# Two graph-network blocks: the node softmax across partitions through TensorE and VectorE instead of GpSimd

## The edit

The column of per-partition maxima is repeated 128 times along the free axis and transposed by TensorE into bank 7 of PSUM, so that every partition holds all 128 values; VectorE then reduces along the free axis, with the sign turned for the maximum. The sum goes the same way. The exponent of the node scores moves ahead of row 0's exponent on ScalarE, and row 0 is finished at the end of row step 0 instead of the start of row step 1. On GpSimd both reductions go; half of the bias constant is added ahead of the loop over adjacency blocks, and the adds to x stand right behind the last normalisation.

```diff
@@ gpsimd
             for g in range(NG):
                 group_rstd(g)
                 load_adj_quarter(0, g)
+            pool.wait_ge(vec_loaded, 64)
+            nc.gpsimd.tensor_scalar(bias_bc[:, :], bias_bc[:, :], 0.5, None, ALU.add).then_inc(xbias_ready, 1)
+            pool.wait_ge(xbias_ready, 1)
             with pool.Fori(1, NG) as b:
...
             for g in range(NG):
                 group_rstd(NG + g)
-            pool.wait_ge(vec_loaded, 64)
-
-            nc.gpsimd.tensor_scalar(bias_bc[:, :], bias_bc[:, :], 0.5, None, ALU.add).then_inc(xbias_ready, 1)
-            pool.wait_ge(vmax_s, 1)
-            nc.gpsimd.partition_all_reduce(v_gmax[:, :], v_max[:, :], P, RED.max).then_inc(vgmax_s, 1)
-            pool.wait_ge(vexp_s, 1)
-            nc.gpsimd.partition_all_reduce(v_gsum[:, :], v_sum[:, :], P, RED.add).then_inc(vgsum_s, 1)
-            pool.wait_ge(xbias_ready, 1)
             pool.wait_ge(z_ready, 2 * NG)
             pool.wait_ge(x1_kept, NG)
@@ scalar
             keep_scores(0, 0)
+            act.wait_ge(vneg_s, 1)
+            nc.scalar.activation(v_exp[:, :], v_sb[:, :], ACT.Exp, bias=v_ngmax[:, 0:1],
+                                 accum_out=v_sum[:, :]).then_inc(vexp_s, 1)
             exp_row(0, 0)
...
-                if i == 0:
-                    act.wait_ge(vneg_s, 1)
-                    nc.scalar.activation(v_exp[:, :], v_sb[:, :], ACT.Exp, bias=v_ngmax[:, 0:1],
-                                         accum_out=v_sum[:, :]).then_inc(vexp_s, 1)
@@ vector
             def node_attention():
 
+                dve.wait_ge(vspread_s, 2)
+                nc.vector.tensor_reduce(v_gsum[:, :], ps[:, 7, P:2 * P], AX.X, ALU.add).then_inc(vgsum_s, 1)
                 dve.wait_ge(vgsum_s, 1)
...
                 s = i % 2
-                if i == 1:
-                    node_attention()
-                    finish_row(0, 0, None)
...
-                if i == 0:
-                    dve.wait_ge(vgmax_s, 1)
-                    nc.vector.tensor_scalar(v_ngmax[:, :], v_gmax[:, :], -1.0, None, ALU.mult).then_inc(vneg_s, 1)
                 transposed_lo(i, 2)
                 transposed_lo(i, 3)
-                if i > 0:
-                    finish_row(i, s, 16 * (i // 2) if i >= 2 else None)
+                if i == 0:
+                    node_attention()
+                finish_row(i, s, 16 * (i // 2) if i >= 2 else None)
 
             masked_half(0, 0, 0)
+            dve.wait_ge(vspread_s, 1)
+            nc.vector.tensor_reduce(v_ngmax[:, :], ps[:, 7, 0:P], AX.X, ALU.max, negate=True).then_inc(vneg_s, 1)
             masked_half(0, 0, 1)
@@ tensor
             def row_products(i):
 
+                if i == 1:
+                    pe.wait_ge(vgsum_s, 1)
                 if i >= 2:
                     pe.wait_ge(o_ready, i - 1)
...
+            def spread_node(n, column, ready):
+                pe.wait_ge(ready, 1)
+                nc.tensor.transpose(ps[:, 7, n * P:(n + 1) * P], column[:, 0:1].broadcast_to([P, P]),
+                                    ident[:, :]).then_inc(vspread_s, 1)
+
             pe.wait_ge(h1_lo, KD * NG)
             score_half(0, 0)
+            spread_node(0, v_max, vmax_s)
             score_half(0, 1)
             for i in range(NT):
                 if i + 1 < NT:
                     score_half(i + 1, 0)
+                if i == 0:
+                    spread_node(1, v_sum, vexp_s)
                 pe.wait_ge(p_ready, i + 1)
```

More of the change, by code:

```diff
@@ L22, in build_two_graph_blocks @@
     AX = mybir.AxisListType
-    RED = bass.bass_isa.ReduceOp
     P = 128
@@ L131, in build_two_graph_blocks @@
         v_max = sb("v_max", [P, 1])
-        v_gmax = sb("v_gmax", [P, 1])
         v_ngmax = sb("v_ngmax", [P, 1])
@@ L174, in build_two_graph_blocks @@
         s1_done, s1_hi, s1_lo, v_ready = sem("s1_done"), sem("s1_hi"), sem("s1_lo"), sem("v_ready")
-        vmax_s, vgmax_s, vneg_s, vexp_s, vgsum_s, vr_s, natt_ready = (
-            sem("vmax_s"), sem("vgmax_s"), sem("vneg_s"), sem("vexp_s"), sem("vgsum_s"), sem("vr_s"),
+        vmax_s, vspread_s, vneg_s, vexp_s, vgsum_s, vr_s, natt_ready = (
+            sem("vmax_s"), sem("vspread_s"), sem("vneg_s"), sem("vexp_s"), sem("vgsum_s"), sem("vr_s"),
             sem("natt_ready"))
```

## The computation

```python
h = jnp.maximum(_layernorm(x), 0.0)
...
node_att = jax.nn.softmax(h @ node_w, axis=0)          # over all 2048 nodes
hh = h @ edge_w
e = jnp.where(adj > 0, hh @ hh.T, NEG_BIG)
edge_att = jax.nn.softmax(e, axis=1)
output = adj * (node_att * edge_att) @ (h @ weight)
x = x + output + bias
```

## The kernel as it stood

| what | value |
|---|---|
| median of three runs | 424.4 us |
| the profiled execution: time, span | 424.13 us, 422.4 us |
| PE busy | 398.4 us (94%) |
| DVE busy | 292.1 us (69%) |
| ACT busy | 261.8 us (62%) |
| POOL busy | 36.2 us (9%) |
| share of the chain that ended last: PE, issue, DVE | 85%, 6%, 5% |

### Its profile

One profiled execution on the slowest core, in us unless ns is written; L12 is line 12 of the kernel. 1 busy time (PEld: TensorE's weight loads), 2 busy tenths in 40 slices (PEclk: granted clock), 3 DMA queues, 4 the chain that ended last, 5 costly groups with the idle time before them and its releaser, 6 DMA issues.

```text
span 422.4 us, 7168 instructions
## 1 busy us (share of the span) xinstructions
PE 398.4 (94%) x2832; PEld 371.0 (88%) x2832; DVE 292.1 (69%) x583; ACT 261.8 (62%) x348; POOL 36.2 (9%) x49
## 2 busy tenths in 40 slices
PE   0799999999999999999999896999999999999996
PEld 0699999999999999999889785888888898889985
DVE  3786489998997999796996436354555555555663
ACT  0354598886976878672656663366566666665551
POOL 3130000100010022001020008000000000000000
PEclk9999999999999999999999996999999999999999
DMA  7863024463335142000050222133233333333000
GB/s 232 233 184 99 2 62 140 103 196 99 99 100 157 41 132 66 1 2 2 0 201 0 101 99 64 61 112 113 102 112 113 112 112 113 113 112 111 16 12 25
DMA packets 18362, 39.68 MB, mean 94 GB/s; under 512 B 2592, under 2 KB 7968, under 8 KB 16288
## 3 DMA queue, kind: packets, MB, share of 16 engines
q1 hardware_dynamic: 8800, 22.55, 15.3%
q0 software_dynamic: 8448, 16.78, 13.6%
q10 hardware_dynamic: 1088, 0.00, 0.1%
HBM read 37.23 MB, written 2.10 MB: 93 GB/s over the span
## 4 chain that ended last, share of the span: by engine, by line
PE 85%; issue 6%; DVE 5%; DMA 1%; ACT 1%; POOL 1%; SPq 0%; DVEq 0%; POOLq 0%; ACTq 0%
PE ps L226 18%; PE ps L971 14%; PE ps L869 7%; PE ps L870 7%; PE ps L884 7%; PE ps L886 7%; PE ps L885 7%; PE ps L975 7%; PE ps L958 6%; PE ps L942 3%; DMA w_raw<-in_L_gnn_W_gcnb_dram 1%; PE ps L827 1%; DVE stage_lo L526 1%; POOL x_sb L316 1%; DVE z_sb L636 0%
## 5 line engine op out<-in xcount | busy, mean ns | idle before, releaser
L971 PE MATMUL ps<-s_hl,pt_hi 128*128 128x512 f32 x256 | 94.3, 406 | 0.0
L458 ACT CAST pt_hi<-ps 128x512 fp32r<-128x512 f32 x64 | 34.8, 589 | 66.1 <-PE ps L958 66.1
L884 PE MATMUL ps<-ab_hi,e_hi 128*128 128x258 f32 x256 | 72.4, 283 | 0.0
L885 PE MATMUL ps<-ab_lo,e_hi 128*128 128x256 f32 x256 | 72.1, 282 | 0.0
L886 PE MATMUL ps<-ab_hi,e_lo 128*128 128x258 f32 x256 | 72.1, 281 | 0.0
L975 PE MATMUL ps<-s_hl,pt_lo 128*128 128x256 f32 x256 | 69.9, 283 | 0.0
L870 PE MATMUL ps<-ab_lo,adj_ring 128*128 128x258 f32 x256 | 61.8, 282 | 0.0
L869 PE MATMUL ps<-ab_hi,adj_ring 128*128 128x258 f32 x256 | 61.8, 282 | 0.0
L971 PEld LDWEIGHTS ps<-s_hl,pt_hi 128*128 128x128 f32 x256 | 48.9, 191 | 10.5
L767 DVE SCALAR_TENSOR_TENSOR o_part<-ps,row_coef,x_sb 128x256 f32<-128x256 f32 x16 | 7.7, 484 | 64.2 <-PE ps L971 54.8
L734 DVE CUSTOM_DVE_ANT_0 em<-ps,mask 128x1024 f32<-128x1024 f32 x32 | 39.0, 1219 | 18.5 <-issue 16.8
(11 more groups left out here) (116 smaller groups left out, 725.4 us busy)
## 6 DMA issues: line engine op xcount, KB each, us to landing
adj_ring<-in_adj_t_dram POOLq DMA_DIRECT2D x16, 1024.0 KB, 5.5
mask<-in_adj_dram SPq DMA_DIRECT2D x16, 1024.0 KB, 4.8
x_sb<-in_x_dram SPq DMA_DIRECT2D x4, 512.0 KB, 7.4
out_dram<-o_sb SPq DMA_DIRECT2D x16, 128.0 KB, 1.7
w_raw<-in_L_gnn_W_sa_dram SPq DMA_DIRECT2D x1, 256.0 KB, 4.9
a_bc<-in_L_gnn_a_sa_dram SPq DMA_DIRECT2D x1, 256.0 KB, 5.4
w_raw<-in_L_gnn_W_gcnb_dram SPq DMA_DIRECT2D x1, 256.0 KB, 5.8
w_raw<-in_L_gnn_edge_w_dram SPq DMA_DIRECT2D x1, 256.0 KB, 6.8
```

Source lines behind the costliest of these rows:

```text
L884: nc.tensor.matmul(ps[:, t, 0:DX], hi, ab_hi[:, j, 0, 0:DX], start=(j == 0), stop=False)
L885: nc.tensor.matmul(ps[:, t, 0:D], hi, ab_lo[:, j, 0, 0:D], start=False, stop=False)
L971: return nc.tensor.matmul(ps[:, 6 + i % 2, :], pt_hi[:, j, :], s_hl[:, j, :, :], start=(j == 0), stop=(j == NT - 1))
```

## Timing with the edit

Change in run time: -1.3%.

The changed kernel takes 418.68 us (median of four runs, 417.83 to 419.17) against 424.15 us (423.86 to 424.89) for the kernel before: ratio 0.9866, 95% interval 0.9849 to 0.9884. The profiled execution took 417.83 us, its span 416.1 us. That execution is the fastest of the four, so the spans differ by 6.3 us (422.4 - 416.1) where the medians differ by 5.5 us.

A forecast was written before the change was run, and what follows sets the result against it. TensorE was taken to bound the kernel, with one hole from GpSimd's late bias add; row 1's saving, 5.8 or 6.4 us by two counts, less 0.3 us for new work, was put at 5.8 us: 418.6 us, range 417.6 to 419.8.

The forecast's parts named there:

- two things together: GpSimd: both reductions leave it, and the bias adds, 9.33 us, go ahead, done before row 0's products end at about 249.
- The saving by row periods: TensorE's row 1: 18.9 us, about 13.1 without the hole by the trend of later rows, so 5.8 us less.
- The other count: TensorE's row 1, counted otherwise: 4.0 us of hole plus about 2.4 us for the clock gives 6.4 us.
- the hole is paid for twice: TensorE in row 1: 4.04 us without a matmul, and a granted clock of 0.74 over that stretch.
- The new work: Two 128-column transposes on TensorE and two short VectorE reductions: 0.1 to 0.4 us of delay, taken as 0.3 us.
- The way to the other side: Hidden-state stage: adds hold VectorE up for their whole 9.33 us, kernel takes 427.9 us; given little, slower 0.02.
- the reason given: VectorE's row 1 in the kernel before: the adds beside it show no such stretching, so the slower case gets little.

## Review

### Why the prediction was right

**The main cause.** The kernel became 5.5 us faster in the medians (424.15 to 418.68 us) because row 0's finish no longer waits for a bias add that GpSimd could start only 7.95 us behind its second partition reduction. That wait made a hole of 4.04 us on TensorE in row 1 and lowered its clock to 1.2 GHz behind it; without it row 1's step fell from 18.92 to 12.47 us, and every later row came 6.27 us earlier.

**What makes the 7.95 us.** They belong to GpSimd's passage from a reduction to a two-operand add, not to the add: a one-column add put behind the maximum waited 6.78 us too, and with the reductions gone an add of the full size started 0.1 us behind VectorE's sum. Nor is the reduction still at work, for in the kernel before VectorE uses the sum as soon as the reduction's row ends, at 246.12:

```profile
245.72 0.40 POOL L309 PARTITION_ALL_REDUCE v_gsum<-v_sum  x1 [14.30 <-ACT v_exp L485]
246.15 0.16 DVE L778 RECIPROCAL v_rsum<-v_gsum 128x1 f32<-128x1 f32 x1 [0.57 <-POOL v_gsum L309]
```

The Trainium skill (GPSIMD Engine Reference, section 2.1, Instruction dispatch) says that the first call of a freshly loaded kernel pays a code load of about 6 us for which the profile shows no instruction. The traces agree that no instruction is shown, and have 6.8 to 8.1 us out of a reduction and 5.6 and 5.9 us into one. That a code load fills this time is not shown by any run.

**Which part of the change was needed.** The prediction credited two things together, the reductions leaving GpSimd and the adds moving ahead. Either alone removes the hole, and row 0's earlier finish is not needed for it. With the reductions off GpSimd and the adds held back behind the sum the kernel took 418.59 us. With the adds ahead and the reductions left on GpSimd and row 0 finished where it was before, row 1's step was 12.47 us as well, yet the kernel took 422.04 us, because GpSimd's pattern select started at 12.34 us instead of 1.54 and all that follows came 4.9 us late. With one more single-column add as GpSimd's last instruction the start was as before, and the time 418.00 us. So the softmax through TensorE is not measurably faster by itself here; it is one of two ways to keep a passage off the path.

**The saving by row periods, 5.8 us: undersized.** The prediction took row 1 without the hole as 13.1 us, by drawing on the 0.6 us by which the next row is shorter than the one before. It took 12.47 us. The step that failed is the extrapolation: row 1's step makes row 2's scores with 256-column products in their first block, row 2's step makes row 3's with 128 columns, and a product of 128 columns takes as long as one of 256. The changed kernel's timeline has the first and second block of both steps (a pair of products starts every 0.24 us with 256 columns, every 0.23 us with 128, every 0.46 us with 512):

```profile
249.85 0.40 PE L224 MATMUL ps<-hh_lo,hh_hi 128*128 128x256 f32 x2
250.09 0.40 PE L224 MATMUL ps<-hh_hi,hh_lo 128*128 128x256 f32 x2
250.33 0.62 PE L224 MATMUL ps<-hh_hi 128*128 128x512 f32 x2
250.79 0.62 PE L224 MATMUL ps<-hh_lo,hh_hi 128*128 128x512 f32 x2
...
262.37 0.39 PE L224 MATMUL ps<-hh_lo,hh_hi 128*128 128x128 f32 x2
262.59 0.39 PE L224 MATMUL ps<-hh_hi,hh_lo 128*128 128x128 f32 x2
262.82 0.69 PE L224 MATMUL ps<-hh_hi 128*128 128x512 f32 x2
```

So row 2's step, 12.55 us, is not shorter than row 1's at all; row 3's, 11.98 us, is, since row 4's scores need no products in that block. The other count, 4.0 us of hole and 2.4 us for the clock, 6.4 us, met the 6.45 us of the trace.

**The clock.** That the hole is paid for twice was right. The granted clock was 0.50 from 258 us, inside the hole, to about 264 us. When the adds of the kernel before were cut by row tile, which left a hole of 2.55 us and gave 421.92 us, the low clock still came: row 1 lost 4.37 us, 1.8 us of it beyond the hole. With one more small add between the reductions the hole was 3.42 us and row 1 lost 5.13 us, 1.7 beyond the hole, against 6.45 and 2.4 us with the hole of 4.04 us. So the low clock cost 1.7 to 2.4 us and did not grow evenly with the hole.

**The new work, 0.3 us: about right.** Row 1's step starts at 249.40 instead of 249.22 us, so the transposes and reductions cost 0.18 us. The kernel that has the adds ahead and keeps its reductions on GpSimd, with an add as GpSimd's last instruction, starts row 1 at 249.22 us, as before, which agrees.

**Luck in the number.** The trace's net saving is 6.45 - 0.18 = 6.27 us, above the 5.8 us that the prediction settled on (less the new work its two counts give 5.5 and 6.1 us). The medians give 5.5 us, since the changed kernel's profiled execution, 417.83 us, is 0.85 us under its median. So the forecast of 418.6 us met the median to 0.1 us by luck: a saving taken too small in row 1, and a median above the profiled execution. The kernel with the adds held back shows how an execution comes to differ: there the last of the first four normalising factors on GpSimd came at 30.07 instead of 28.92 us, and everything behind it stayed 1.2 us late. That the changed kernel's slower executions differ in the same place has no trace, and stays open.

**The way to the other side** was that the adds, now beside the hidden-state stage, hold VectorE up for up to 9.3 us. They did not: VectorE was busy 10.88 us between 215 and 228 us before and 10.89 after, and TensorE's first score product starts at 229.60 us in both. But the reason given, that no stretching showed beside the adds of the kernel before, was a misreading: a row coefficient stood there for 0.44 us instead of 0.16, until the adds ended at 263.40.

```profile
262.98 0.44 DVE L760 TENSOR_TENSOR row_coef<-row_rsum,row_flag 128x1 f32<-128x1 f32 x1
```

With the adds held back, two small VectorE instructions beside them were stretched further, the node coefficients from 0.23 to 2.30 us and a row coefficient from 0.16 to 1.94 us. Row 1's step was 12.47 us all the same, because TensorE had row 2's scores to make.

### What to carry to other kernels

Count the passages on GpSimd between partition reductions and ordinary adds, which took 5.6 to 8.1 us each here, and put them where nothing waits; an engine that is busy 9% of the span can still set a row's end. The last instruction counts too: with a reduction last, the kernel with the adds ahead took 422.04 us, and with a small add behind it 418.00 us. When a hole on TensorE is taken out, look at the granted clock behind it, and add what it cost.

### What the runs showed of the hardware

- What GpSimd did last in an execution seems to be felt in the next, as far as the starts of these kernels show: with a reduction last, the first pattern select started at 12.34 us, behind 11.12 us without a visible instruction; with an add last it started at 1.54 us.
- Some VectorE instructions that read only SBUF stand still beside GpSimd's adds. Beside adds of about 2.4 us each the node coefficients took 2.30 us instead of 0.23 and a row coefficient 1.94 instead of 0.16. With the adds cut into sixteen of about 0.7 us a row coefficient took 3.88 us, until the last of them ended, so adds that follow each other at once can hold it through several. A reciprocal (0.16 us) and the row flag (0.19 us) kept their length beside the same adds, and so did instructions with a PSUM operand (0.48 us for the row's finish). The Trainium skill (GPSIMD Engine Reference, section 1, Specifications) says that GpSimd shares its SBUF interfaces with VectorE, and names instructions with two SBUF inputs or in a two-port mode; the row coefficient has two such inputs, so the trace agrees. The node coefficients' instruction has one large input, and no run shows in which mode it ran.
- A TensorE product of 128 columns in this kernel's rounded 32-bit type took as long as one of 256 (0.23 and 0.24 us for a pair), one of 512 twice that (0.46 us).
